# Pairs of vector products as one 2048-column instruction, and a remainder matmul that spans 128 rows

## The chip, the cores and the metric

One Trainium2 chip runs the kernel on its 8 cores, each on 256 of the 2048 samples, with no traffic between cores. The metric is the device time in microseconds of the slowest core. The engines of a core are called PE (TensorE, with PEld for its weight loads), DVE (VectorE), ACT (ScalarE), POOL (GpSimd) and SP, which only issues transfers.

## What is computed

For each sample, 32 embedding rows of 32 values are gathered into `x[b, m, d]`. A compressed interaction network of three layers follows, then a small MLP:

```
e = stack of tbl_f[ids[:, f]]                                # (B, 32, 32)
z0 = relu(einsum('bhd,bmd,ohm->bod', x, x, W0) + b0)         # 128 rows; first 64 are h, the rest "direct"
z1 = relu(einsum('bhd,bmd,ohm->bod', h, x, W1) + b1)         # 128 rows; first 64 are h1, the rest "direct"
z2 = relu(einsum('bhd,bmd,ohm->bod', h1, x, W2) + b2)        # 1 row
z  = sum over d of the direct rows and z2                    # 129 features
y  = relu(relu([z, dense] @ W_top1 + b_top1) @ W_top2 + b_top2) @ W_top3
```

## The kernel before

**Tiling.** A core's 256 samples are 16 chunks of 16 samples; the columns of a chunk are its 16 x 32 = 512 pairs (b, d). The products h·x and x·x lie on 128 partitions: a rotated copy of x (tiles `XE`, `XL`, loaded by DMA from a doubled copy of x in HBM) times a replicated copy of h or x in PSUM (`hrep`, or `pz0` for layer 0). W0 and W1 are rearranged by the host to match the rotations.

**Slots.** The work is a stream of slots. Each slot is one product of 1024 columns (two 512-column tiles) on DVE (`product`, L495 to L501), and then its matmuls into `pz0` (layer 0, for the chunk of the next step) or `pz1` (layer 1, for this step's chunk). A step has ten slots, at positions 0 to 9: two of layer 0 (positions 0 and 1, from `XE`), and eight of layer 1 (2 to 5 from `XE`, 6 to 9 from `XL`). The table `HOW` (L39) gives each slot a letter. `w`: PE multiplies the f32 product as it is, with four passes (L824). `g`: ACT casts the product to a rounded high part `Phi` (L643), POOL subtracts to get the low part `Plo` (L453), and PE does six one-pass matmuls (L818, L819, L834). `v` is as `g` with the subtraction on DVE (L506), and `p` is as `v` with the product in PSUM (`pP`). Most steps read `gwgwgwpwgw`; steps 12 to 14 read `ggwggwpggw`. Products outside PSUM go round a ring `P` of 6 places; a product waits until the slot six places before has been used up (`ring_is_free`).

**Order.** All order is written out by hand, per engine, with semaphores between. PE goes by `TENSOR_ORDER`: the high part of a slot in slot order, low parts some two slots behind, layer 0 with a lag of about one slot. DVE makes the products in slot order, with its other duties pinned to positions. ACT too runs strictly in program order: casts, the copy of x into `pz0` at position 8 (`spread_x`, L658, needed by the next step's first product), the copies of h into `hrep` (L664), `h_out` at position 6 (L673), and others.

**The remainder.** The pairs of features at distance 16, which the rotations leave out, are 16 rows per chunk. Their high part, low part and weights' low part are stacked on 64 rows, so that one matmul of 64 rows per chunk (`x_main`, L838 to L843) closes `pz0`. Odd and even chunks use rows 0 to 63 and 64 to 127 in turn. In each even step, DVE waits for two transfers `XX` (L367), multiplies (`px_product`, L515, after position 1) and, after ACT's cast (L651), writes `PXc` (`px_low`, L524, after position 2). When `x_main` of a chunk is done, ACT's `h_out` writes h; SP, whose queue is in order, then issues the two `hrepS` transfers (L378), the `XX` transfers of the next two chunks where it is their turn (L367), and after these the large ones, `XL` and `XE`.

Of the kernel before, what the change touches and what calls it, by code (L numbers as in the profile page):

```python
# [5 lines left out]
F32 = mybir.dt.float32  # L6
F32R = mybir.dt.float32r
I32 = mybir.dt.int32
ALU = mybir.AluOpType
# [8 lines left out]
T = 512  # L18
SB = T // D
NQ = B // SB  # L20
# [26 lines left out]
SLOT_RING, PART_RING = 6, 7  # L47
EARLY_RING, LATE_RING = 3, 1
DIRECT_RING = 3

HEAD_GATHERS = QUAD * GATHERS
FIRST_STEP_GATHERS_AT = [2, 2, 3, 3]
# [37 lines left out]
SLOTS = [x for q in range(-1, NQ) for x in STEPS[q]]  # L90
# [5 lines left out]
def at_px(step):  # L96
    return 1 if step == -1 else AT_PX


def at_px_low(step):  # L100
    return {-1: 1, 0: 4}.get(step, AT_PX_LOW)
# [6 lines left out]
def vector_lows(n):  # L108

    behind = [SLOTS[n - 1]] if n and SLOTS[n].step == SLOTS[n - 1].step else []  # L110
    if n + 1 == len(SLOTS) or SLOTS[n + 1].step != SLOTS[n].step:
        behind.append(SLOTS[n])
    return [x for x in behind if x.how in "pv"]
# [58 lines left out]
    assert _x.step not in PX_STEPS or _x.step == -1 or _x.how != "p" or not AT_PX <= _x.at <= AT_PX_LOW  # L172


def slot_of(q, kind, at):
    return next(x for x in SLOTS if (x.q, x.kind, x.at) == (q, kind, at))


def ends(q, kind):

    return max((x for x in SLOTS if (x.q, x.kind) == (q, kind)), key=lambda x: x.done)
# [7 lines left out]
def px_rows(q):  # L189

    first = 64 * ((q + 1) % 2)
    return slice(first, first + PX_ROWS)


def px_place(step):

    chunks = PX_STEPS[step]
    return slice(px_rows(chunks[0]).start, px_rows(chunks[-1]).stop), PX_ORDER.index(step) % 2


def build(nc, table, ids, dense_ctx, w0_d, w0x_d, w1_d, w2_d, consts_d, ones_d, spread_d,
          W_top1, b_top1, W_top2, b_top2, W_top3, out):
    ctx = ExitStack()
    with ctx:
        def sb(name, shape, dt=F32):
            return ctx.enter_context(nc.sbuf_tensor(name, shape, dt))

        def ps(name, shape):
            return ctx.enter_context(nc.psum_tensor(name, shape, F32))

        def sem(name):
            return ctx.enter_context(nc.semaphore(name))
# [10 lines left out]
        XE, XL = sb("XE", [128, EARLY_RING, 4, T]), sb("XL", [128, LATE_RING, 4, T])  # L223
# [4 lines left out]
        P = sb("P", [128, SLOT_RING, 2, T])  # L228
        Phi, Plo = sb("Phi", [128, PART_RING, 2, T], F32R), sb("Plo", [128, PART_RING, 2, T], F32R)
        PXhi, PXc = sb("PXhi", [128, T], F32R), sb("PXc", [128, 2, T], F32R)  # L230

        direct = sb("direct", [128, DIRECT_RING, T])
        h1f_rows, h1 = sb("h1f_rows", [128, T]), sb("h1", [128, T], F32R)
# [4 lines left out]
        feat = sb("feat", [128, B])  # L238

        W0hi, W0lo = sb("W0hi", [128, W0_TILES, 128], F32R), sb("W0lo", [128, W0_TILES, 128], F32R)  # L240
        W0x = sb("W0x", [128, 128], F32R)
        W1f = sb("W1f", [128, W1_TILES, 128])
        W1hi, W1lo = sb("W1hi", [128, W1_TILES, 128], F32R), sb("W1lo", [128, W1_TILES, 128], F32R)
        W2hi, W2lo = sb("W2hi", [128, W2_TILES, 128], F32R), sb("W2lo", [128, W2_TILES, 128], F32R)
        W0xhi = sb("W0xhi", [128, 128], F32R)
# [3 lines left out]
        b0t, b1t, b2t, sign_t, minus_t, keep_t, low_t = (consts[:, n:n + 1] for n in range(7))  # L249
# [7 lines left out]
        y, y_last = xrepS[0:1, 0:MLP_BLOCKS[0][1]], xrepS[0:1, MLP_BLOCKS[0][1]:B]  # L257
# [3 lines left out]
                    for n in range(2))  # L261
        w0x = wtz[:, 0:4 * 128].rearrange("p (t n) -> p t n", n=128)
# [3 lines left out]
        pz0, pz1, pV = ps("pz0", [128, T]), ps("pz1", [128, 2, T]), ps("pV", [128, T])  # L266
# [7 lines left out]
        w0_sum, w_hi, w_lo, zeroed = sem("w0_sum"), sem("w_hi"), sem("w_lo"), sem("zeroed")  # L274
# [8 lines left out]
        h_loaded = [sem(f"h_loaded{half}") for half in range(2)]  # L283
        made, hi_ready, low_v, low_g, main_done = (sem("made"), sem("hi_ready"), sem("low_v"), sem("low_g"),
                                                   sem("main_done"))
        px_made, pxhi_ready = sem("px_made"), sem("pxhi_ready")
        z0_done, z0_read, z1_read = sem("z0_done"), sem("z0_read"), sem("z1_read")
        h1_ready, h1lo_ready, direct_used = sem("h1_ready"), sem("h1lo_ready"), sem("direct_used")
        v_done, q_done, z2_sum, z2_ready = sem("v_done"), sem("q_done"), sem("z2_sum"), sem("z2_ready")
# [15 lines left out]
        def products_at(x):  # L305
            return pP[:, :, :] if x.how == "p" else P[:, x.place % SLOT_RING, :, :]
# [168 lines left out]
        def _(dve):  # L475
            def ring_is_free(x):
                if x.how != "p" and x.place >= SLOT_RING:
                    old = IN_SBUF[x.place - SLOT_RING]
                    if old.how == "w":
                        dve.wait_ge(main_done, old.done)  # L480
                    else:
                        dve.wait_ge(low_sem[old.how], old.low)

            def factors(x):
                if x.kind == "L1":
                    dve.wait_ge(hrep_ready, 2 * x.q + x.half + 1)
                    other = hrep[:, x.half, :]
                else:
                    dve.wait_ge(xrep_ready, x.q + 1)
                    other = pz0[:, :]  # L490
                rotated, loaded, value = rotations_of(x)
                dve.wait_ge(loaded, value)
                return rotated, other

            def product(x):  # L495
                if x.how == "p" and x.psum_free:
                    dve.wait_ge(low_v, x.psum_free)
                ring_is_free(x)
                rotated, other = factors(x)
                nc.vector.tensor_tensor(products_at(x), rotated, other.unsqueeze(1).broadcast_to([128, 2, T]),  # L500
                                        ALU.mult).then_inc(made, 1)  # L501
# [15 lines left out]
            def px_low(step):  # L517

                rows, r = px_place(step)
                n = PX_ORDER.index(step)  # L520
                dve.wait_ge(pxhi_ready, n + 1)
                if n >= 2:
                    dve.wait_ge(z0_done, PX_STEPS[PX_ORDER[n - 2]][-1] + 1)
                nc.vector.scalar_tensor_tensor(PXc[rows, r, :], pP[rows, 0, :], low_t[rows, :],  # L524
                                               PXhi[rows, :].bitcast(F32), ALU.mult, ALU.subtract).then_inc(low_v, 1)
# [6 lines left out]
            def direct_sum(q):  # L532
# [3 lines left out]
                else:  # L536
                    dve.wait_ge(z1_last, 1)
                nc.vector.tensor_reduce(feat[:, SB * q:SB * q + SB],
                                        direct[:, q % DIRECT_RING, :].rearrange("p (b d) -> p b d", d=D),
                                        AX.X, ALU.add).then_inc(direct_used, 1)  # L540

            def z2_product(k):
                if k >= 1:
# [13 lines left out]
            nc.vector.memset(hT_rows[H:128, :], 0.0)  # L557
            nc.vector.memset(h1f_rows[H:128, :], 0.0)
            nc.vector.memset(W2f[H:128, :], 0.0)
            nc.vector.memset(z2m[:, :, :, :, :], 0.0).then_inc(zeroed, 1)  # L560


# [7 lines left out]
            dve.wait_ge(w_hi, 2)  # L570
            nc.vector.tensor_tensor(W0lo[:, :, :], w0a, W0hi[:, :, :].bitcast(F32), ALU.subtract).then_inc(w_lo, 1)
            dve.wait_ge(w0_sum, 4)
            nc.vector.scalar_tensor_tensor(W0x[:, :], W0xhi[:, :].bitcast(F32), keep_t, w0x[:, 3, :],
                                           ALU.mult, ALU.add).then_inc(w_lo, 1)

            def w1_low():
                dve.wait_ge(w_hi, 3)
                dve.wait_ge(w1_loaded, 16)
                nc.vector.tensor_tensor(W1lo[:, :, :], W1f[:, :, :], W1hi[:, :, :].bitcast(F32),
                                        ALU.subtract).then_inc(w_lo, 1)  # L580
# [4 lines left out]
                nc.vector.tensor_tensor(W2lo[:, :, :], w2, W2hi[:, :, :].bitcast(F32), ALU.subtract).then_inc(w_lo, 1)  # L585

            w1_low()
            for n, x in enumerate(SLOTS):
                q = x.step
                product(x)  # L590
                for y in vector_lows(n):
                    low_part(y)
                if q in PX_STEPS and x.at == at_px(q):
                    px_product(q)
                if q in PX_STEPS and x.at == at_px_low(q):
                    px_low(q)
                if (q, x.at) == (1, 1):
                    w2_low()
                if q >= QUAD + 1 and q % QUAD == 1 and x.at == AT_Z2:
                    z2_product(q // QUAD - 1)  # L600
                if q >= 1 and x.at == AT_H1LO:
                    h1_low(q - 1)
                if q >= 1 and x.at == AT_DIRECT:
                    direct_sum(q - 1)

            def z1_direct_last():
                q = NQ - 1
                dve.wait_ge(main_done, ends(q, "L1").done)
                dve.wait_ge(direct_used, q - DIRECT_RING + 1)
                nc.vector.tensor_scalar(direct[H:128, q % DIRECT_RING, :], pz1[H:128, q % 2, :], b1t[H:128, :], 0.0,  # L610
                                        ALU.add, ALU.max).then_inc(z1_last, 1)
# [10 lines left out]
            first, end = MLP_BLOCKS[-1]  # L622
# [13 lines left out]
        def _(act):  # L636
# [38 lines left out]
            def z0_direct(q):  # L675
                act.wait_ge(z0_done, q + 1)
                if q >= DIRECT_RING:
                    act.wait_ge(direct_used, q - DIRECT_RING + 1)
                nc.scalar.activation(direct[0:H, q % DIRECT_RING, :], pz0[H:128, :], ACT.Relu,
# [114 lines left out]
        def _(pe):  # L794
# [43 lines left out]
            def x_main(q):  # L838

                n = PX_TURN[q]  # L840
                pe.wait_ge(low_v, PX_LOW[PX_ORDER[n]][1])
                nc.tensor.matmul(pz0[:, :], W0x[px_rows(q), :], PXc[px_rows(q), n % 2, :], start=False,  # L842
                                 stop=True).then_inc(z0_done, 1)  # L843

            def spread_first_h():
# [134 lines left out]
            for part, x in TENSOR_ORDER:  # L980
                q = x.step
# [86 lines left out]
```

## Time and profile before

| | us |
|---|---|
| median of 3 runs (lowest, highest) | 325.93 (323.6, 327.74) |
| the profiled execution, its own time | 324.23 |
| its span on the slowest core, core 1 | 322.4 |
| spans of the eight cores | 316.3 to 322.4 |
| PE busy, share of the span | 303.1, 94% |
| DVE busy | 261.9, 81% |
| POOL busy | 221.5, 69% |
| ACT busy | 184.4, 57% |

The profiled execution took 1.8 us more than its longest span. Busy time counts an engine as busy while an instruction of its own runs. Matmuls overlap one another, and the profile's start of a matmul that follows an f32 one lies a little ahead of its passes, which then shows as a longer duration: distances between starts tell more than durations.

### The profile page before, as it was taken

What the parts mean: (1) busy time and instruction counts of PE and PEld (TensorE: products, weight loads), DVE (VectorE), ACT (ScalarE), POOL (GpSimd) and SP (SyncE); (2) the same over time, 40 slices, a digit from 0 to 9 for tenths busy, and PEclk for the clock granted to TensorE, in tenths of its full rate; (3) what the DMA queues carried; (4) which work ended last, traced back from release to release, by engine and by line L of the source; (5) the groups of instructions that cost most, each with busy time, mean ns of one, the idle gap of its engine ahead of it and who ended that gap; (6) DMA issues with size and microseconds to landing.
All of it is one profiled execution on the core that took longest, in us unless ns stands there. A gap on an engine that the chain in (4) does not pass through costs nothing.

```text
span 322.4 us, 3474 instructions; the slowest of 8 cores (316.3 to 322.4 us)
## 1 busy us (share of the span) xinstructions
PE 303.1 (94%) x1045; PEld 190.4 (59%) x1045; DVE 261.9 (81%) x261; ACT 184.4 (57%) x255; POOL 221.5 (69%) x133
## 2 busy tenths in 40 slices
PE   0596899999999999999999999999998999999997
PEld 0484345556565565655666566556664767666766
DVE  2707697989996999599998996899969996978361
ACT  1303244637675677466675674767737787856532
POOL 2825760797698669777987698489875896962500
PEclk9999699999999999999999999999999999999997
DMA  6286778794798666864968394948582838070000
GB/s 169 79 177 171 199 229 226 222 256 166 143 284 212 257 158 239 181 261 78 355 144 321 66 318 84 328 84 294 119 262 108 245 128 218 5 194 11 2 0 0
DMA packets 25895, 56.36 MB, mean 175 GB/s; under 512 B 5235, under 2 KB 11140, under 8 KB 23700
## 3 DMA queue, kind: packets, MB, share of 16 engines
q1 hardware_dynamic: 23172, 53.35, 54.9%
q0 software_dynamic: 2048, 1.05, 3.8%
q10 hardware_dynamic: 656, 1.74, 1.9%
q8 instruction: 8, 0.13, 0.2%
q14 instruction: 11, 0.09, 0.1%
HBM read 46.16 MB, written 2.10 MB: 150 GB/s over the span
## 4 chain that ended last, share of the span: by engine, by line
PE 81%; issue 7%; DMA 5%; DVE 2%; ACT 2%; SPq 1%; DVEq 0%; ACTq 0%
PE pz L824 36%; PE pz L818 12%; PE pz L834 12%; PE pz L819 11%; DMA XE<-x 3%; DMA XX<-x 2%; PE pz L842 2%; PE pV L867 1%; PE pV L866 1%; DVE pP L515 1%; PE pz L935 1%; PE pz L955 1%; DVE P L500 1%; PE pV L876 1%; ACT Phi L643 1%
## 5 line engine op out<-in xcount | busy, mean ns | idle before, releaser
L453 POOL TENSOR_TENSOR Plo<-P,Phi 128x1024 fp32r<-128x1024 f32 x65 | 156.1, 2410 | 55.0 <-ACT Phi L643 53.5
L824 PE MATMUL pz<-P,W1f 128*128 128x512 f32 x228 | 109.8, 608 | 1.5 <-issue 1.3
L643 ACT CAST Phi<-P 128x1024 fp32r<-128x1024 f32 x70 | 73.1, 1048 | 38.1 <-DVE P L500 34.8
L446 POOL DMA_INDIRECT XG<-in_table,ids_t x64 | 65.2, 1019 | 26.2 <-issue 10.0
L500 DVE TENSOR_TENSOR P<-XE,hrep 128x1024 f32<-128x1024 f32 x61 | 71.6, 1212 | 2.9 <-issue 2.8
L818 PE MATMUL pz<-Phi,W1lo 128*128 128x512 f32 x142 | 71.3, 502 | 0.7 <-ACT Phi L643 0.7
L824 PEld LDWEIGHTS pz<-P,W1f 128*128 128x128 f32 x228 | 43.3, 193 | 39.6 <-issue 35.3
L500 DVE TENSOR_TENSOR P<-XL,hrep 128x1024 f32<-128x1024 f32 x49 | 58.3, 1212 | 0.0
L819 PE MATMUL pz<-Phi,W1hi 128*128 128x512 f32 x142 | 56.1, 395 | 0.0
L500 DVE TENSOR_TENSOR P<-XE,pz 128x1024 f32<-128x1024 f32 x31 | 36.6, 1218 | 12.7 <-PE pz L834 7.9
L834 PE MATMUL pz<-Plo,W1hi 128*128 128x512 f32 x142 | 45.6, 420 | 0.0
L818 PEld LDWEIGHTS pz<-Phi,W1lo 128*128 128x128 f32 x142 | 26.8, 188 | 16.0 <-issue 10.1
L819 PEld LDWEIGHTS pz<-Phi,W1hi 128*128 128x128 f32 x142 | 26.8, 189 | 12.6 <-issue 8.4
L834 PEld LDWEIGHTS pz<-Plo,W1hi 128*128 128x128 f32 x142 | 26.4, 189 | 8.7 <-issue 3.7
L643 ACT CAST Phi<-pP 128x1024 fp32r<-128x1024 f32 x19 | 19.2, 1012 | 14.0 <-DVE pP L500 11.8
L973 PE MATMUL pz<-W0hi 128*128 128x512 f32 x53 | 15.2, 453 | 12.0 <-ACT W0hi L740 12.0
L824 PE MATMUL pz<-P,hid 128*128 128x512 f32 x56 | 26.0, 592 | 0.0
L506 DVE TENSOR_TENSOR Plo<-pP,Phi 128x1024 fp32r<-128x1024 f32 x19 | 23.2, 1222 | 2.0 <-ACT Phi L643 1.8
L651 ACT CAST PXhi<-pP 128x512 fp32r<-128x512 f32 (+1 forms) x10 | 5.8, 584 | 26.2 <-DVE pP L515 20.8
L973 PEld LDWEIGHTS pz<-W0hi 128*128 128x128 f32 x53 | 11.7, 225 | 14.9 <-ACT W0hi L740 12.0
L515 DVE TENSOR_TENSOR pP<-XX 128x512 f32<-128x512 f32 (+1 forms) x10 | 10.7, 1068 | 9.6 <-DMA XX<-x 9.5
L500 DVE TENSOR_TENSOR pP<-XL,hrep 128x1024 f32<-128x1024 f32 x15 | 18.3, 1220 | 0.0
(102 smaller groups left out, 293.6 us busy)
## 6 DMA issues: line engine op xcount, KB each, us to landing
XE<-x SPq DMA_DIRECT2D x32, 512.0 KB, 8.5
XL<-x SPq DMA_DIRECT2D x16, 1024.0 KB
hrepS<-hT_rows SPq DMA_DIRECT2D x30, 256.0 KB
xrepS<-x SPq DMA_DIRECT2D x16, 256.0 KB
XX<-x SPq DMA_DIRECT2D x16, 192.0 KB
x<-XG SPq DMA_DIRECT2D x32, 64.0 KB
W1f<-in_w ACTq DMA_DIRECT2D x1, 1024.0 KB, 7.8
XG<-in_table,ids_t POOLq DMA_INDIRECT x64
```

The lines of the kernel that those rows point to most:

```text
L446: nc.gpsimd.indirect_dma_start(XG[:, c, D * b:D * b + D], None, table, bass.IndirectOffsetOnAxis(ap=idx[:, n:n + 1], axis=0)).then_inc(xg_ ...
L453: nc.gpsimd.tensor_tensor(Plo[:, r, :, :], products_at(x), Phi[:, r, :, :].bitcast(F32), ALU.subtract).then_inc(low_g, 1)
L500: nc.vector.tensor_tensor(products_at(x), rotated, other.unsqueeze(1).broadcast_to([128, 2, T]), ALU.mult).then_inc(made, 1)
L506: nc.vector.tensor_tensor(Plo[:, r, :, :], products_at(x), Phi[:, r, :, :].bitcast(F32), ALU.subtract).then_inc(low_v, 1)
L515: nc.vector.tensor_tensor(pP[rows, 0, :], XX[rows, 0, :], XX[rows, 1, :], ALU.mult).then_inc(px_made, 1)
L643: nc.scalar.copy(Phi[:, (x.part - 1) % PART_RING, :, :], products_at(x)).then_inc(hi_ready, 1)
L818: nc.tensor.matmul(acc, lo_w[:, first + t, :], Phi[:, r, t, :], start=begins and t == 0, stop=False)
L819: nc.tensor.matmul(acc, hi_w[:, first + t, :], Phi[:, r, t, :], start=False, stop=False)
L824: last = nc.tensor.matmul(acc, whole_w[:, first + t, :], whole[:, t, :], start=begins and t == 0, stop=t == 1 and x.kind == "L1" and x is ...
L834: last = nc.tensor.matmul(acc, hi_w[:, first + t, :], Plo[:, r, t, :], start=False, stop=t == 1 and x.kind == "L1" and x is ends(x.q, "L1"))
L842: nc.tensor.matmul(pz0[:, :], W0x[px_rows(q), :], PXc[px_rows(q), n % 2, :], start=False, stop=True).then_inc(z0_done, 1)
L973: nc.tensor.matmul(pz1[:, 0, :], W0hi[:, 0, :], W0hi[:, :, :].rearrange("p t n -> p (t n)"), start=True, stop=True)
```

## The change

Two things are done.

First, in steps 2 to 14 two neighbouring slots of a step whose first position is even, neither of which is `p`, and whose two ring places lie side by side, are made by one DVE instruction of 2048 columns. It waits for both ring places, then for both factors. It reads four 512-column tiles and the same replicated factor four times over, and adds 2 to the semaphore `made`. By the rule `in_pair`, this holds for 41 pairs: ten at positions 0 and 1, nine at 2 and 3 (steps 2, 4, 5, 6, 8, 10, 12, 13, 14), eleven at 4 and 5, and eleven at 8 and 9 (steps 2, 4 and 6 to 14). In nearly all of them the first slot is a `g` and the second a `w`. The subtractions and other duties that stood between the two slots' products now come behind the pair.

Second, `x_main` uses all 128 rows: `W0x` has one tile per parity of the chunk, with zeros in the other 64 rows, and the moving side is the whole of `PXc`. For that, DVE clears `W0x` (256 columns) and `PXc` (1024 columns) in the opening, writes the weights in two halves, and two early `px_low` wait for the clearing.

```diff
+PAIRED = (2, NQ - 1)
...
+def in_pair(n):
+    if n + 1 == len(SLOTS):
+        return False
+    x, y = SLOTS[n], SLOTS[n + 1]
+    return (PAIRED[0] <= x.step < PAIRED[1] and x.at % 2 == 0 and (x.step, x.at + 1) == (y.step, y.at)
+            and "p" not in (x.how, y.how) and x.place % SLOT_RING + 1 < SLOT_RING)
...
-        W0x = sb("W0x", [128, 128], F32R)
+        W0x = sb("W0x", [128, 2, 128], F32R)
...
+            def both_products(x, y):
+                ring_is_free(x)
+                ring_is_free(y)
+                _, other = factors(x)
+                factors(y)
+                tile, r = (XE, x.q % EARLY_RING) if x.u < 2 else (XL, x.q % LATE_RING)
+                first = x.place % SLOT_RING
+                nc.vector.tensor_tensor(P[:, first:first + 2, :, :].rearrange("p a t n -> p (a t) n"), tile[:, r, :, :],
+                                        other.unsqueeze(1).broadcast_to([128, 4, T]), ALU.mult).then_inc(made, 2)
...
                 dve.wait_ge(pxhi_ready, n + 1)
+                if n < 2:
+                    dve.wait_ge(px_cleared, 1)
...
+            nc.vector.memset(W0x[:, :, :].bitcast(F32), 0.0)
             nc.vector.memset(z2m[:, :, :, :, :], 0.0).then_inc(zeroed, 1)
...
             dve.wait_ge(w0_sum, 4)
-            nc.vector.scalar_tensor_tensor(W0x[:, :], W0xhi[:, :].bitcast(F32), keep_t, w0x[:, 3, :],
-                                           ALU.mult, ALU.add).then_inc(w_lo, 1)
+            dve.wait_ge(zeroed, 2)
+            for half in range(2):
+                rows = slice(64 * half, 64 * half + 64)
+                last = nc.vector.scalar_tensor_tensor(W0x[rows, half, :], W0xhi[rows, :].bitcast(F32), keep_t[rows, :],
+                                                      w0x[rows, 3, :], ALU.mult, ALU.add)
+            last.then_inc(w_lo, 1)
...
             w1_low()
+            nc.vector.memset(PXc[:, :, :].bitcast(F32), 0.0).then_inc(px_cleared, 1)
             for n, x in enumerate(SLOTS):
                 q = x.step
-                product(x)
+                if in_pair(n):
+                    both_products(x, SLOTS[n + 1])
+                elif not (n and in_pair(n - 1)):
+                    product(x)
...
-                nc.tensor.matmul(pz0[:, :], W0x[px_rows(q), :], PXc[px_rows(q), n % 2, :], start=False,
+                nc.tensor.matmul(pz0[:, :], W0x[:, (q + 1) % 2, :], PXc[:, n % 2, :], start=False,
                                  stop=True).then_inc(z0_done, 1)
```

## Rows read from the trace of the kernel before

**Rows 1.** Spans of the cores: core, span, mean granted TensorE clock.
```profile
core 7: 321.7 us, clock 0.989
```

**Rows 2.** The page, part 1: busy us, share of the span, instructions.
```profile
PE 303.1 (94%) x1045; PEld 190.4 (59%) x1045; DVE 261.9 (81%) x261; ACT 184.4 (57%) x255; POOL 221.5 (69%) x133
```

**Rows 3.** The page, part 4: the chain that ended last, by engine.
```profile
PE 81%; issue 7%; DMA 5%; DVE 2%; ACT 2%; SPq 1%; DVEq 0%; ACTq 0%
```

**Rows 4.** Groups by shape, core 1: xcount | busy us, mean ns | idle before.
```profile
L643 ACT CAST Phi<-P 128x1024 fp32r<-128x1024 f32 x70 | 73.1, 1048 | 38.1 <-DVE P L500 34.8 <-PE pz L824 2.2 <-issue 0.5
L500 DVE TENSOR_TENSOR P<-XE,hrep 128x1024 f32<-128x1024 f32 x61 | 71.6, 1212 | 2.9 <-issue 2.8
...
L529 DVE TENSOR_TENSOR h<-pz,h 64x512 fp32r<-64x512 f32 x15 | 10.3, 684 | 0.5
...
L658 ACT COPY pz<-xrepS 128x512 f32<-128x512 f32 x16 | 9.4, 585 | 7.1 <-DMA xrepS<-x 7.0
...
L579 DVE TENSOR_TENSOR W1lo<-W1f,W1hi 128x2048 fp32r<-128x2048 f32 x1 | 2.3, 2293 | 0.8 <-ACT W1hi L743 0.8
...
L555 DVE MEMSET XX<- 32x1024 f32 x1 | 0.9, 912 | 0.3 <-issue 0.3
```

**Rows 5.** Timeline of PE, core 1, two stretches: start us, us, instruction.
```profile
129.95 0.63 PE L834 MATMUL pz<-Plo,W1hi 128*128 128x512 f32 x2
130.42 1.88 PE L824 MATMUL pz<-P,W1f 128*128 128x512 f32 x4
131.73 0.80 PE L818 MATMUL pz<-Phi,W1lo 128*128 128x512 f32 x1
...
210.84 0.62 PE L834 MATMUL pz<-Plo,W0hi 128*128 128x512 f32 x2
211.39 0.50 PE L842 MATMUL pz<-PXc,W0x 64*128 64x512 f32 x1
211.81 1.98 PE L824 MATMUL pz<-P,W1f 128*128 128x512 f32 x4
213.24 0.79 PE L818 MATMUL pz<-Phi,W1lo 128*128 128x512 f32 x1
```

**Rows 6.** Timeline of the weight loads, core 1: the remainder matmul's.
```profile
211.38 0.18 PEld L842 LDWEIGHTS pz<-PXc,W0x 64*128 64x128 f32 x1 [0.36 <-issue]
```

**Rows 7.** Timelines of DVE, core 1, into step 12, and of PE at its end.
```profile
233.38 2.35 DVE L500 TENSOR_TENSOR P<-XE,pz 128x1024 f32<-128x1024 f32 x2
238.95 2.15 DVE L515 TENSOR_TENSOR pP<-XX 128x512 f32<-128x512 f32 x1 [3.21 <-DMA XX<-x]
241.01 1.21 DVE L500 TENSOR_TENSOR P<-XE,hrep 128x1024 f32<-128x1024 f32 x1
...
242.36 1.52 PE L824 MATMUL pz<-P,W1f 128*128 128x512 f32 x3
```

**Rows 8.** Timelines of ACT and PE, core 1: three slots, cast and first matmul.
```profile
73.88 1.05 ACT L643 CAST Phi<-P 128x1024 fp32r<-128x1024 f32 x1
75.31 0.80 PE L818 MATMUL pz<-Phi,W1lo 128*128 128x512 f32 x1
...
140.12 1.05 ACT L643 CAST Phi<-P 128x1024 fp32r<-128x1024 f32 x1
142.42 0.80 PE L818 MATMUL pz<-Phi,W1lo 128*128 128x512 f32 x1
...
279.05 1.05 ACT L643 CAST Phi<-P 128x1024 fp32r<-128x1024 f32 x1
280.47 0.50 PE L818 MATMUL pz<-Phi,W1lo 128*128 128x512 f32 x1
```

**Rows 9.** The same on core 7, position 2 of step 10.
```profile
206.85 1.05 ACT L643 CAST Phi<-P 128x1024 fp32r<-128x1024 f32 x1
208.04 0.47 PE L818 MATMUL pz<-Phi,W1lo 128*128 128x512 f32 x1 [0.76 <-ACT Phi L643]
```

**Rows 10.** Waits of core 1: in total, times, longest us.
```profile
DVE pP L500 <- DMA XE<-x: 8.5, 1, 8.5
```

More of the change, by code:

```diff
@@ L285, in build @@
                                                    sem("main_done"))
-        px_made, pxhi_ready = sem("px_made"), sem("pxhi_ready")
+        px_made, pxhi_ready, px_cleared = sem("px_made"), sem("pxhi_ready"), sem("px_cleared")
         z0_done, z0_read, z1_read = sem("z0_done"), sem("z0_read"), sem("z1_read")
```

## The prediction

> **What bounds the kernel now.** I read the page's busy times first: PE is busy for 94% of the span, DVE for 81% [rows 2]. The chain of waits comes next: 81% of it is PE, 2% each DVE and ACT, 5% transfers [rows 3]. So in the stream PE sets the pace, and DVE time as such is not what the kernel lacks. The timelines then show how far ahead of PE the other engines are, since PE feels a later product once that lead is used up. I call lead the time from the end of a slot's cast (or product, for a `w`) to the moment at which PE takes it. PE also needs some 0.14 us after a cast when it is starved: in step 10 of core 7 the cast ends at 207.90 and PE, idle for 0.76 us, starts at 208.04 [rows 9]. And the recorded start of a matmul behind an f32 one is early by 0.4 us, the excess of its 0.80 over 0.40 us, as in step 2's slot [rows 8].
>
> **The remainder matmul.** Without it, from a pair of low-part matmuls over four f32 ones to the next slot PE needs 131.73 - 129.95 = 1.78 us. With it in between, the same stretch is 213.24 - 210.84 = 2.40 us [rows 5]. The matmul thus costs 0.62 us. A 512-column one-pass matmul of 128 rows costs half of what two take, (130.42 - 129.95)/2 = 0.235 us [rows 5], so 0.385 us of it is owed to something else. The rows show to what: the loads of the neighbours run under the matmul ahead of them, while the load of the 64-row tile starts only at 211.38, after the load engine sat idle for 0.36 us, and together with its own matmul [rows 6]; the next instruction starts 0.42 us later rather than 0.23. Both changes of shape, into 64 rows and out, stop the early load. With 128 rows on both sides I expect neither. There are 16 such matmuls, one a chunk. The first stands in the opening, where PE waits for DVE anyway. Gain: 15 x 0.385 = 5.8 us, all on PE, thus on the path. Its bounds are 0 (if the load isn't what costs) and 16 x 0.39 = 6.2 us. The Trainium skill, in "TensorEngine Tiling (Array Packing)", section "Key Properties", says that changing the tiling mode drains the engine; the trace agrees, with 0.62 instead of 0.235 us.
>
> **The joined products, DVE's own time.** One product takes 1212 ns, and 2048 columns took 2293 ns in the one instruction of that size [rows 4]. Back to back, two of 1024 take 2.35 us [rows 7], so a pair saves 0.06 us, and 41 pairs 2.4 us. As PE is the bound and DVE waits for others in places, I cost this at nothing for PE, with 0.1 us a step of added lead.
>
> **The joined products, when they are ready.** The second product of a pair is ready as before, the first 2293 - 1212 = 1.08 us later [rows 4]. Its cast, low part and matmuls come that much later. Nothing is lost where the lead exceeds 1.08 us, plus 0.2 us by which PE now arrives earlier after a shorter remainder matmul. So I look for the leads.
> - The usual case, position 2 of step 6: the cast ends at 141.17, PE starts at 142.42, lead 1.25 - 0.14 + 0.40 = 1.5 us [rows 8]. It holds: 0.
> - Step 2, position 2, behind the wait for `XX`: 75.31 - 74.93 = 0.38, lead 0.38 - 0.14 + 0.40 = 0.64 us [rows 8]. PE stalls 1.28 - 0.64 = 0.6 us. Step 4 is of the same build, and I price it alike: 0.6.
> - Step 12, position 2: `XX` lands late (3.21 us of wait, and L515 takes 2.15 us, where L529 does as many columns in 0.68), the product ends at 242.22, and PE starts 0.14 us behind it, at 242.36, as a starved PE does. Lead 0 [rows 4, 7]. Stall 1.2 us.
> - Step 14, position 4: cast to 280.10, PE at 280.47 with 0.1 us of excess: lead 0.37 - 0.14 + 0.10 = 0.33 us [rows 8]. PE is here a whole 0.39 earlier: stall 1.08 + 0.39 - 0.33 - 0.1 = 1.0 us.
>
> These don't repay each other. The `XX` transfers are issued behind `h_out`, which waits for the remainder matmul of the step before; so whatever stalls PE in one step moves the next round. Core 1: 0.6 + 0.6 + 1.2 + 1.0 = 3.4 us lost against 5.8 gained, 2.4 us shorter.
>
> The metric goes by the slowest core, and core 7 is only 0.7 us shorter at 321.7 us [rows 1]. There position 2 of step 10 has no lead at all [rows 9]; I count steps 2, 8, 10 and 12 as of this kind at 1.2 us each (an estimate from this one and step 12 of core 1), step 4 at 0.6 and step 14 at 1.0: 6.4 us lost, 0.6 us longer. Cores with few late `XX` keep about 4 us. The slowest core is the one with late transfers, so the kernel as a whole gains less than core 1's sum: between -2.4 and +0.6 us I take -1.2. A pair also waits for its second ring place and its second factor before it begins, up to one product (1.13 us) sooner than now; where the leads are long DVE runs ahead and can wait, and where they are short the ring is free, so I cost this at 0, with 1.1 us a place as the other end.
>
> **The opening.** Cleared are 1024 and 256 columns, 0.9 us and a quarter of it [rows 4], and one more small instruction is issued, 1.5 us in all. DVE waits 8.5 us there for the first `XE` [rows 10], so they cost nothing; uncovered they would cost the 1.5. The first two `px_low` wait for a clearing that lies before them on the same engine.
>
> **Sum.** The profiled execution took 324.23 us over a span of 322.4, 1.7 us (0.5%) below the median 325.93. From the median: 325.93 - 1.2 = **324.7 us**. Its own range runs from -3 to +1 us, 323 to 327.
>
> **Rivals.**
> - **The remainder's gain comes whole (320.1 us).** For it: the usual lead exceeds 1.08 us, and how late `XX` lands can differ in each run. Against: the slowest core is the one with zero leads. 325.93 - 5.8 = 320.1.
> - **The x copy is late at the step's end (330 us).** This ends on the other side. Position 8's cast must precede ACT's `spread_x`, on which the next step's first product waits. Today, counted from product 8's end, cast and copy take 1.05 + 0.59 = 1.64 us while DVE does product 9 and `h1_low`, 1.13 + 0.68 = 1.81 us [rows 4]: hidden. With 8 and 9 joined, DVE has only the 0.68 left and waits 0.95 us. It happens in steps 2, 4, 6, 8, 10 and 12 (7 and 11 have a low part in between; 9 and 13 wait for PE anyhow): 5.7 us of DVE. DVE has room: 94% less 81% of 322.4 us over 16 steps are 2.6 us a step at most [rows 2]. So it decides where the room was already used up by late transfers. If four fifths reach PE on the slowest core beside core 7's +0.6: 325.93 + 0.6 + 4.6 = 331; with half, 329. I take 330.
> - **128 rows change nothing for PE (329 us).** If the cost lies in the wait for `PXc` or in the switch of PSUM target, 5.8 us fail and the 3.4 stay: 325.93 + 3.4 = 329.3. Against: the load is late though `PXc` is ready long before. The Trainium skill, "TensorE: Matmul & The Clock Gate", section "LDWEIGHTS (loading the stationary operand)", says that a load of 32 rows takes as long as one of 128; by that alone the change would give nothing.
>
> **Chances.** Forecast 0.50, whole gain 0.24, late x copy 0.17, no gain for PE 0.09. The range takes in the rivals' centres but for the far end of the late copy: 319.5 to 330.5. The ends of 2% (6.5 us, about what a measurement of this kernel can tell from no change) are 319.4 and 332.4. Above the whole gain there is only DVE's 2.4 us: faster by over 2% gets 0.06, slower by over 2% 0.07 from the tail of the late copy, the rest 0.87.
>
> **What would show it.** In the profile after: L842 with 128 rows, starting 0.23 us after the matmul ahead and followed 0.23 us later, 16 times. L500 with 2048 columns 41 times at 2.29 us. New idle time of PE, about 1 us a piece, at position 2 behind late `XX` and at position 4 of step 14, released by ACT's cast or DVE. Waits of DVE for `pz` L658 in even steps would speak for the second rival. I would be wrong if PE stalls at usual leads, or if `XX` lands at other moments than now.

## The result

The changed kernel takes 322.86 us (median of 20 runs) against 325.00 us of the kernel before (median of 20). The ratio is 0.9938, with a 95% interval from 0.9914 to 0.9962: 2.0 us shorter. Forecast were 1.2 us less, with 3 us less to 1 us more as the forecast's own range, and 324.7 us. The forecast counted from 325.93 us, the median of three runs; from 325.00 the same 1.2 us give 323.8. So the difference lies inside that range, while 322.86 us lies 0.1 us below its lower end of 323. Ratios leave out executions in which cores ran at a lower granted clock and took longer, and so all first runs of the last four experiments, on a chip where the kernel before took 339.2 us and the four kernels 337.1 to 338.8.

The page of the changed kernel, of core 7, has these lines where the page before has [rows 2] and [rows 3]:

```profile
span 321.0 us, 3480 instructions; the slowest of 8 cores (311.0 to 321.0 us)
...
PE 298.2 (93%) x1045; PEld 191.3 (60%) x1045; DVE 260.7 (81%) x223; ACT 183.2 (57%) x255; POOL 220.1 (69%) x133
...
PEclk9999989997999999999999999999999999999996
...
PE 56%; DMA 15%; DVE 10%; issue 8%; ACT 4%; SPq 3%; POOL 2%; DVEq 1%; ACTq 0%
```

PE has 4.9 us less of busy time, and the chain that ends last runs over PE for only 56% of the span, where it was 81%. A quarter of it now lies with transfers and DVE. One slice of the granted clock, the tenth (72 to 80 us), has a 7; the page before has only nines after the opening.

The spans of the eight cores tell more:

```profile
core 0: 312.7 us, clock 0.988
core 1: 320.1 us, clock 0.982
core 2: 311.0 us, clock 0.983
core 3: 320.4 us, clock 0.981
core 4: 320.7 us, clock 0.978
core 5: 312.8 us, clock 0.990
core 6: 312.4 us, clock 0.989
core 7: 321.0 us, clock 0.981
```

Before, all cores lay between 316.3 and 322.4 us. Now four lie at 311 to 313 and four at 320 to 321. The time of a run is that of the slowest, so most of what the four shorter cores gained doesn't show in it.

The four long cores are one of each pair of neighbours: 0 and 1, 2 and 3, 4 and 5, 6 and 7. That holds in all 19 executions of the changed kernel that are counted; which of the two is the long one differs from execution to execution. On the mean the shorter core of a pair takes 312.3 us and the longer 319.2. For the kernel before it is 317.0 and 321.7 (12 executions, taken with the first experiments below), and for the changed kernel without joined products, the first experiment below, 312.4 and 316.5 (5 executions). So the 128-row remainder gave both cores some 5 us, and the joined products took 2.7 us back from the longer core of a pair and nothing from the shorter. Why one of two neighbours lags, no run here shows.

**The remainder matmul.** PE's timeline on core 7 around it, to be held against [rows 5]:

```profile
111.32 0.62 PE L865 MATMUL pz<-Plo,W0hi 128*128 128x512 f32 x2
111.78 0.40 PE L873 MATMUL pz<-PXc,W0x 128*128 128x512 f32 x1
112.02 1.45 PE L855 MATMUL pz<-P,W1f 128*128 128x512 f32 x3
```

And its weight load, to be held against [rows 6]:

```profile
111.55 0.19 PEld L873 LDWEIGHTS pz<-PXc,W0x 128*128 128x128 f32 x1
```

The load runs from 111.55 to 111.74 us, under the matmul ahead. The remainder starts 0.23 us behind that one and is followed after 0.24 us; it was 0.32 and 0.42 us, and another 0.1 us was lost one instruction later (from 211.81 to 213.24 it is 1.43 us, from 130.42 to 131.73 only 1.31). A load of 64 rows took 0.18 us and one of 128 rows takes 0.19, so the number of rows did not matter to the load itself, as the Trainium skill has it in "TensorE: Matmul & The Clock Gate", section "LDWEIGHTS (loading the stationary operand)". What mattered is the moment at which it could start. The Trainium skill says that a change of tiling mode drains TensorE ("TensorEngine Tiling (Array Packing)", section "Key Properties"). The trace agrees with that: with the shape kept, the load starts under the matmul ahead, and the matmul takes 0.24 us in place of 0.62. The old remainder also went back and forth between rows 0 to 63 and 64 to 127; the padding removed that too, and no run tells the two apart.

What this is worth over the stream can be read from the first and the last remainder of the stream on a core without a stall of PE in between, before (core 4) and after (core 2):

```profile
41.26 0.50 PE L842 MATMUL pz<-PXc,W0x 64*128 64x512 f32 x1
...
273.98 0.50 PE L842 MATMUL pz<-PXc,W0x 64*128 64x512 f32 x1
```

```profile
41.46 0.80 PE L873 MATMUL pz<-PXc,W0x 128*128 128x512 f32 x1
...
269.22 0.40 PE L873 MATMUL pz<-PXc,W0x 128*128 128x512 f32 x1
```

The 14 steps between took 232.7 us and take 227.8 us. The recorded start at 41.46 is 0.4 us early (its duration is 0.80 instead of 0.40), so the stretch is 227.4 us: 5.3 us less on these two cores, or 0.38 us a step. The term of 0.385 us a remainder holds.

**The joined products.** Three groups of core 7, each with its count | busy us, mean ns | idle before:

```profile
L512 DVE TENSOR_TENSOR P<-XE,hrep 128x2048 f32<-128x2048 f32 x20 | 45.5, 2278 | 0.7 <-ACT hrep L695 0.7
...
L512 DVE TENSOR_TENSOR P<-XL,hrep 128x2048 f32<-128x2048 f32 x11 | 25.1, 2277 | 0.0
...
L512 DVE TENSOR_TENSOR P<-XE,pz 128x2048 f32<-128x2048 f32 x10 | 22.9, 2288 | 12.8 <-ACT pz L689 12.6
```

They are 20 + 11 + 10 = 41 instructions of 2.28 us, as expected. The idle time in the last line, 12.6 us of waiting for ACT's copy of x, is what the second rival described; on this core the kernel before had 0.7 us of it.

Where PE loses time is position 2 of step 2. These are rows of the timelines of DVE, ACT and PE on core 7, one behind the other (start us, us, instruction, and in brackets the idle time before it and what ended it):

```profile
71.45 1.00 DVE L535 TENSOR_TENSOR pP<-XX 128x512 f32<-128x512 f32 x1 [3.15 <-DMA XX<-x]
72.36 2.28 DVE L512 TENSOR_TENSOR P<-XE,hrep 128x2048 f32<-128x2048 f32 x1
...
74.72 1.04 ACT L674 CAST Phi<-P 128x1024 fp32r<-128x1024 f32 x1 [1.11 <-DVE P L512]
...
72.06 1.88 PE L855 MATMUL pz<-P,hid 128*128 128x512 f32 x4
75.91 0.47 PE L849 MATMUL pz<-Phi,W1lo 128*128 128x512 f32 x1 [1.98 <-ACT Phi L674]
```

`XX` lands late, the joined product holds its first half back until 74.64, and PE stands idle for 2.0 us. By the distances between starts it loses 0.16 us more than the brackets show: from 72.06 to 75.91 it is 3.85 us, where an undisturbed core needs 1.31 and the early recorded start another 0.40. Stalls are counted in this way from here on, so this one is 2.1 us. Then the clock falls. The busy time by stretch on that core (stretch, its length, PE, PEld, DVE, ACT, POOL, then the granted clock and the transfers' share and GB/s):

```profile
74.00:76.00 2.00, 0.09 (x1) 0.12 (x2) 2.00 (x3) 1.27 (x2) 0.15 (x1) 1.00 1.02 405
76.00:78.00 2.00, 2.00 (x7) 1.58 (x8) 2.00 (x2) 1.46 (x3) 2.00 (x1) 0.69 0.59 205
78.00:80.00 2.00, 2.00 (x4) 0.91 (x3) 1.99 (x3) 1.91 (x3) 1.84 (x3) 0.50 0.00 0
80.00:82.00 2.00, 2.00 (x8) 1.31 (x7) 2.00 (x3) 1.64 (x3) 1.84 (x2) 0.96 0.29 37
```

Shortly after the stall, once PE has run a few matmuls at full speed, the granted clock is 0.50, which is 1.2 GHz, the lower of its two levels, until a little after 80 us. The missing clock in the last three stretches adds up to (0.31 + 0.50 + 0.04) x 2 = 1.7 us of PE's full speed. Cores 1, 3, 4 and 7 have this stall, of 2.1 to 2.5 us, and a fall of the clock with it (on core 4 it begins just before PE resumes); these are the four cores at 320 to 321 us. But the stall and the clock are not all that sets them apart. They were behind before it: the second remainder matmul starts at 43.0 us on their mean and at 40.6 on that of the four others. At the fifth, behind the stall, it is 94.8 against 88.2. So of a lag of 6.6 us, 2.4 date from the opening and 4.2 from the stall and the clock.

### The profile page after: what moved, and what is told of

Same layout as the page of the kernel before. It is cut to its first block, busy times and chain, and to the rows that moved or that the text cites. A ratio compares the mean times of both kernels' runs of the same rounds, so it can differ in the third digit from the quotient of the medians.

```text
span 321.0 us, 3480 instructions; the slowest of 8 cores (311.0 to 321.0 us)
## 1 busy us (share of the span) xinstructions
PE 298.2 (93%) x1045; PEld 191.3 (60%) x1045; DVE 260.7 (81%) x223; ACT 183.2 (57%) x255; POOL 220.1 (69%) x133
## 3 DMA queue, kind: packets, MB, share of 16 engines
q0 software_dynamic: 2048, 1.05, 3.6%
## 4 chain that ended last, share of the span: by engine, by line
PE 56%; DMA 15%; DVE 10%; issue 8%; ACT 4%; SPq 3%; POOL 2%; DVEq 1%; ACTq 0%
PE pz L855 23%; PE pz L865 9%; PE pz L849 8%; PE pz L850 8%; DMA XX<-x 6%; DVE P L512 4%; DMA XG<-in_table,ids_t 3%; DMA XE<-x 3%; DVE P L520 3%; POOL XG L456 2%; DMA ids_t<-in_ids 1%; SPq L388 1%; ACT Phi L674 1%; DMA hrepS<-hT_rows 1%; DVE pP L520 1%
## 5 line engine op out<-in xcount | busy, mean ns | idle before, releaser
L855 PE MATMUL pz<-P,W1f 128*128 128x512 f32 x228 | 107.4, 597 | 2.0 <-DVE P L520 1.4
L456 POOL DMA_INDIRECT XG<-in_table,ids_t x64 | 64.0, 999 | 23.8 <-issue 9.1
L849 PE MATMUL pz<-Phi,W1lo 128*128 128x512 f32 x142 | 69.7, 491 | 2.5 <-ACT Phi L674 2.3
L512 DVE TENSOR_TENSOR P<-XE,hrep 128x2048 f32<-128x2048 f32 x20 | 45.5, 2278 | 0.7 <-ACT hrep L695 0.7
L512 DVE TENSOR_TENSOR P<-XE,pz 128x2048 f32<-128x2048 f32 x10 | 22.9, 2288 | 12.8 <-ACT pz L689 12.6
L520 DVE TENSOR_TENSOR P<-XL,hrep 128x1024 f32<-128x1024 f32 x27 | 32.4, 1211 | 0.0
L855 PE MATMUL pz<-P,hid 128*128 128x512 f32 x56 | 27.5, 621 | 3.0 <-DVE P L520 3.0
L520 DVE TENSOR_TENSOR P<-XE,hrep 128x1024 f32<-128x1024 f32 x21 | 24.8, 1214 | 3.6 <-PE hrep L881 2.6
L512 DVE TENSOR_TENSOR P<-XL,hrep 128x2048 f32<-128x2048 f32 x11 | 25.1, 2277 | 0.0
L855 PEld LDWEIGHTS pz<-P,hid 128*128 128x128 f32 x56 | 11.1, 200 | 13.7 <-issue 12.8
```

Source lines behind the costliest of these rows:

```text
L456: nc.gpsimd.indirect_dma_start(XG[:, c, D * b:D * b + D], None, table, bass.IndirectOffsetOnAxis(ap=idx[:, n:n + 1], axis=0)).then_inc(xg_ ...
L512: nc.vector.tensor_tensor(P[:, first:first + 2, :, :].rearrange("p a t n -> p (a t) n"), tile[:, r, :, :], other.unsqueeze(1).broadcast_to ...
L849: nc.tensor.matmul(acc, lo_w[:, first + t, :], Phi[:, r, t, :], start=begins and t == 0, stop=False)
L855: last = nc.tensor.matmul(acc, whole_w[:, first + t, :], whole[:, t, :], start=begins and t == 0, stop=t == 1 and x.kind == "L1" and x is ...
```

## Experiments

All kernels ran in the same way, against the kernel before on the same chip.

**Without any joined product.** Only the remainder is left of the change.

```diff
-PAIRED = (2, NQ - 1)
+PAIRED = (NQ, NQ)
```

> The changed kernel without any joined product: the remainder matmul has 128 rows, all products are 1024 columns. My theory (the remainder gives 15 x 0.385 = 5.8 us on PE's path, the joined products give back part of it): 5.8 us shorter than before, ratio 0.982 (0.979 to 0.986), and shorter than the changed kernel (0.994) by 1.2%. Rival 'the joined products cost nothing on PE': the ratio of the changed kernel, 0.994, since then 2 us is all that the remainder is worth. In the trace my theory wants no idle stretch of PE near 1 us or more between 50 and 290 us on most cores, and no fall of the granted clock there.

Measured: 0.986 (0.9833 to 0.9887), 4.5 us shorter. The joined products thus cost, and the rival by which the remainder alone is worth only 2 us falls. The ratio lies at the upper end of what I expected: 5.8 us on PE's path became 4.5. The reason is in the trace. At position 2 of step 2 PE waits for the cast here too, on all eight cores, 0.5 to 0.7 us longer than an undisturbed PE would; this is core 7:

```profile
71.90 0.47 PE L849 MATMUL pz<-Phi,W1lo 128*128 128x512 f32 x1 [0.57 <-ACT Phi L674]
```

On the slowest core, core 6 at 318.9 us, DVE waits 6.4 us for `XX` in all. No core has a fall of the clock in the stream. So a faster PE runs into the transfers without any pair too, but more gently; the longest stall, on core 5 at step 8, is 1.9 us.

**Only the joined products**, with the remainder left at 64 rows: the kernel before, with `in_pair`, `both_products` and the loop of the diff, and nothing else.

> The kernel before with the joined products alone: the remainder matmul stays at 64 rows, nothing more is cleared. My theory: slower than before by about what the changed kernel falls short of the remainder's gain, 5.8 - 2.0 = 3.8 us, ratio 1.012 (1.006 to 1.018). Rival 'joined products save DVE's fixed cost and that reaches the time': 0.993 to 1.000. A third, that the losses only come when PE arrives earlier: 1.000 to 1.005.

Measured: 1.0086 (1.0062 to 1.011), 2.8 us longer. Together with the 4.5 us of the run before this gives 1.7 us shorter; the two together gave 2.0. So the two parts add up, nearly. By itself, joining the products makes this kernel slower, and it does so with the old remainder too, so the third expectation (1.000 to 1.005) falls with the second. The shorter core of a pair takes 317.6 us on the mean and the longer 323.5, where it was 317.0 and 321.7: here too the longer one pays more.

**No pairs at positions 2 and 3**, where `XX` is waited for.

```diff
-    return (PAIRED[0] <= x.step < PAIRED[1] and x.at % 2 == 0 and (x.step, x.at + 1) == (y.step, y.at)
+    return (PAIRED[0] <= x.step < PAIRED[1] and x.at in (0, 4, 8) and (x.step, x.at + 1) == (y.step, y.at)
```

> The changed kernel with pairs at positions 0/1, 4/5 and 8/9 only; positions 2 and 3, behind the wait for XX, are two products again. If what the joined products cost is the late first product at position 2 behind late XX (with the fall of the clock that follows the longest stall, at step 2), most of the loss goes: ratio 0.984 (0.981 to 0.988). If the loss is spread over all pairs by their number (9 of 41 are here): 0.991 to 0.993. If it is the late copy of x at the step's end (position 8/9): as the changed kernel, 0.994.

Measured: 0.9938 (0.9914 to 0.9962), the same as with these pairs. In the trace no core has a fall of the clock in the stream, and the longest stall at step 2 is down to 1.4 us. But four cores have it and a fifth has 1.1 us, each with a second of 0.5 us four microseconds later, at the pair at 4 and 5. The expectation that this one position holds most of the loss is refuted. What is spared there must be lost elsewhere; the ratio doesn't tell where.

**Pairs from step 3 on.**

```diff
-PAIRED = (2, NQ - 1)
+PAIRED = (3, NQ - 1)
```

> The changed kernel with pairs from step 3 on; step 2 has none. In the changed kernel's trace four cores of eight stall PE for 2.1 to 2.5 us at step 2, and their granted clock is at 0.5 for 3.4 us right after; they are the four cores that are 8 us longer than the rest. If this one place sets the slowest core, the ratio is 0.985 (0.981 to 0.988), hardly worse than without any pair. If the cost is spread over the steps: 0.992 to 0.994.

Measured: 0.9909 (0.9879 to 0.9938), between the two expectations, with an interval that reaches into both. The stalls at step 2 are at most 0.7 us, as without pairs. But core 4, the slowest of this run with 319.7 us, has one of 3.2 us at step 8, with the same fall of the clock behind it:

```profile
170.00:174.00 4.00, 1.53 (x4) 0.38 (x2) 4.00 (x4) 1.69 (x3) 1.79 (x2) 1.00 0.95 353
174.00:178.00 4.00, 3.42 (x8) 2.69 (x9) 4.00 (x3) 3.37 (x5) 3.35 (x2) 0.57 0.02 6
```

Step 2 is the most frequent place of the loss, not its only one.

**Two instructions, one late signal.** The waits stay ahead of the first, and nothing is joined; both products are told of behind the second.

```diff
-                nc.vector.tensor_tensor(P[:, first:first + 2, :, :].rearrange("p a t n -> p (a t) n"), tile[:, r, :, :],
-                                        other.unsqueeze(1).broadcast_to([128, 4, T]), ALU.mult).then_inc(made, 2)
+                for z in (x, y):
+                    rotated, _ = factors(z)
+                    last = nc.vector.tensor_tensor(products_at(z), rotated,
+                                                   other.unsqueeze(1).broadcast_to([128, 2, T]), ALU.mult)
+                last.then_inc(made, 2)
```

> The changed kernel, but each pair is two instructions of 1024 columns again, with all waits ahead of the first and one signal for both, behind the second. If lateness of the first product is what the pairs cost: ratio 0.993 to 0.997, as the changed kernel (0.994) or a little more. If the long instruction as such costs: 0.986, as without pairs.

Measured: 0.9933 (0.9899 to 0.9968), the changed kernel's 0.9938 again.

**Two instructions, a signal each.** The same, with `.then_inc(made, 1)` on both.

> As the run before, but each of the two products gives its own signal. Left of the pair are the waits ahead of the first and the moved px_low and subtractions. If lateness is the cause: 0.986 (0.983 to 0.989). If the earlier waits or the moved duties are the cause: 0.992 to 0.995.

Measured: 0.9861 (0.9814 to 0.9909), the ratio of the kernel without any pair (0.986). This kernel and the one with the late signal differ in nothing but the moment at which the first product is told of. Their intervals still overlap, between 0.9899 and 0.9909, and this one rests on four counted runs. But each falls on the value that lateness had foretold, and the changed kernel and the one without pairs are apart by the same step with intervals that don't touch (0.9833 to 0.9887 and 0.9914 to 0.9962). So the cost is the late first product, 0.7 to 0.8% of the time. The long instruction, the earlier waits and the moved duties show no share of it; one below some 0.4% could not be told here. How the two look at position 2 of step 2, first with the late signal (core 0), then with a signal each (core 0):

```profile
72.37 2.34 DVE L512 TENSOR_TENSOR P<-XE,hrep 128x1024 f32<-128x1024 f32 x2
75.99 0.47 PE L850 MATMUL pz<-Phi,W1lo 128*128 128x512 f32 x1 [2.56 <-ACT Phi L675]
```

```profile
73.46 2.34 DVE L512 TENSOR_TENSOR P<-XE,hrep 128x1024 f32<-128x1024 f32 x2
75.95 0.47 PE L849 MATMUL pz<-Phi,W1lo 128*128 128x512 f32 x1 [0.55 <-ACT Phi L674]
```

From the start of the products to PE it is 3.62 us in the one and 2.49 us in the other. The difference of 1.13 us is one product, back to back. (The wait of PE differs by more, as `XX` came later against PE in the first.) Not every core of the second kernel was spared: PE of core 3 stood still for 2.4 us at the same place, so the late signal is not the only way into such a stall.

**No pairs at positions 8 and 9.**

```diff
-    return (PAIRED[0] <= x.step < PAIRED[1] and x.at % 2 == 0 and (x.step, x.at + 1) == (y.step, y.at)
+    return (PAIRED[0] <= x.step < PAIRED[1] and x.at in (0, 2, 4) and (x.step, x.at + 1) == (y.step, y.at)
```

> The changed kernel with pairs at 0/1, 2/3 and 4/5 only. If the copy of x that comes late behind the pair at 8/9 reaches PE: 0.989 to 0.992. If it is hidden behind PE's work: 0.994, as the changed kernel.

Measured: 0.9909 (0.9878 to 0.994). This is within what the late copy of x would give, but the interval reaches the changed kernel's own ratio: inconclusive on the time. On the mechanism the trace is plain. DVE's waits for the copy on core 7, changed kernel and then this one:

```profile
DVE P L512 <- ACT pz L689: 12.6, 7, 3.7
```

```profile
DVE P L512 <- ACT pz L689: 4.2, 2, 3.8
```

Two of the seven waits remain; over the eight cores it is 3.8 to 7.7 us in place of 7.8 to 12.7. But on cores 1, 2 and 7 PE now stands still for 1.2 to 1.3 us at position 2 of step 4, where the changed kernel lost 0.6 us at most, and on cores 1 and 2 again at step 8, where it lost nothing. This is core 1 at step 4:

```profile
110.69 0.47 PE L849 MATMUL pz<-Phi,W1lo 128*128 128x512 f32 x1 [1.09 <-ACT Phi L674]
```

So part of what the earlier copy of x frees may be lost again at the joined products behind `XX`; that is not tested by itself.

**No pairs, and half of `XX` earlier.** From the kernel without pairs; SP issues the first of the two `XX` transfers before `XL` and `XE`, the second where it was.

```diff
             for q in range(NQ):
+                if q >= 1 and q + 1 in PX_STEPS:
+                    load_px(PX_STEPS[q + 1][0])
                 if q:
                     load_late(q)
...
                 if q + 1 in PX_STEPS:
-                    for chunk in PX_STEPS[q + 1]:
+                    for chunk in PX_STEPS[q + 1][q >= 1:]:
                         load_px(chunk)
```

> The kernel without pairs, and SP issues the first of the two XX transfers of a round at the start of its turn, ahead of XL and XE. If XX's landing holds back the rest of the 5.8 us: 0.982 to 0.985, waits of L537 for XX under 2 us in all where the kernel without pairs had 2 to 6. If other loads are as late: 0.986.

Measured: 0.9818 (0.9777 to 0.986), 5.9 us shorter, the median at 319.94 us. It beats both kernels, and is the best that was run. Against the kernel without pairs (0.986) the intervals overlap, so this step by itself is likely rather than shown. The waits for `XX` on the slowest core, 6.4 us without the early transfer (core 6) and 0.9 with it (core 6 too), fell, if one core of each run is held against the other, as expected:

```profile
DVE pP L535 <- DMA XX<-x: 6.4, 4, 2.8
```

```profile
DVE pP L537 <- DMA XX<-x: 0.9, 2, 0.6
```

No core waits more than 1.4 us for `XX` there. In exchange `XL`, now issued behind an `XX`, is waited for longer: 5.8 us in all on core 0 and 6.8 on core 2, where without the early transfer it is at most 3.4 us. PE still stands still once on each of these two, for 1.8 us at step 8 and 2.0 at step 10.

## Why the prediction was right, and where not

- **Sign, size, range.** The time went down by 2.0 us, 1.2 were forecast. The sum was made of a gain and a loss of several microseconds each. The gain was read rightly from rows. In the loss, errors made up for each other: core 7 was priced at 6.4 us, and its trace has 2.1 at step 2, 1.7 for the clock, and 0.5, 0.6 and 0.4 at steps 4, 12 and 14, together 5.3 us. That is near, but over other places than forecast, and this part is luck.
- **The remainder matmul: 0.385 us each, 5.8 us in all.** Right in its mechanism and its size on PE: 0.38 us a step in the trace. Only 4.5 us of it reach the time when it is done alone. I had set this 5.8 against losses at the joined products only; the 1.3 us that a faster PE loses to the transfers by itself were not a term of the sum. The rival in which 128 rows change nothing fell: the wait for `PXc` and the switch of PSUM target that it named are still there, and the gain came.
- **The joined products lose 3.4 us on core 1 (up to 6.4 on core 7).** Measured as time: 2.8 us alone, 2.5 us on top of the remainder (4.5 less 2.0). The cause that I gave, a first product that comes 1.08 us late, is the one that the pair of experiments with two signals confirmed. The usual lead held, as forecast: at position 2 of step 6 PE goes on with 0.1 us or less lost on all cores.
- **The places.** Step 2 was priced at 0.6 to 1.2 us. It took 2.1 to 2.5 us of PE's time on four cores and nothing on the four others. This term was mis-sized. By the comparisons above 1.1 us of it is the pair, and 0.7 us stands there without pairs too. The rest, up to 0.7 us, came with `XX`: on core 7 its product ended 12.4 us after `h_out` began, against 11.7 us on core 7 of the kernel without pairs. Why it was later I can't say from these runs. Steps 8 and 10, priced at 1.2 us each on core 7, took nothing on any core; the missing lead that core 7 of the kernel before showed at step 10 did not return. Steps 4, 12 and 14 stalled by 0.4 to 0.6 us, where they stalled at all, and 0.6 to 1.2 were given.
- **The clock.** That a stall could bring the granted clock down was in no term of the sum. In the changed kernel's trace it adds 1.7 us to each of the four stalls of step 2. How much of the median it makes up isn't settled: without pairs at 2 and 3 no core has such a fall, and the ratio is the same.
- **"The slowest core gains least."** Right. Between the two profiled executions the slowest core went from 322.4 to 321.0 us, while core 5 gained 8.1 us. Core numbers mislead here, as the longer core of a pair is now one and now the other. By pairs, the shorter core took 317.1 us on the mean and takes 312.2, and the longer 321.4 and 320.6.
- **The late copy of x.** A rival with 0.17. Its waits came: 7.8 to 12.7 us of DVE a core where there were 0.7 to 3.9. That four fifths or a half of the 5.7 us would reach PE is not borne out; without these pairs the ratio is 0.9909 instead of 0.9938, which is 0.9 us and within the noise.
- **DVE's own saving of 2.4 us costed at nothing.** The kernel with two instructions and one late signal, which has lost it, and the changed kernel don't differ (0.9933 and 0.9938). Right, as far as such a difference can be told.
- **The other terms at nothing.** The earlier waits for ring place and factor are kept in the kernel with a signal each, whose ratio is that of the kernel without pairs: right. For the opening no run was made; the second remainder starts at 42.7 us on the mean of the eight cores before and at 41.8 after, so nothing speaks for a loss there.

## What to carry to other kernels

Where one engine is the bound, a longer instruction on another saved nothing here, and it held back its first half: price it as lateness, one instruction's length at each place where the lead is shorter, and look for those places behind waits for transfers. A matmul of 64 rows amid ones of 128 cost 0.62 us instead of 0.23 here, so padding with zeros to the neighbours' shape paid off at once. And when the bound engine gets faster, look at once for which transfer it then runs into; here one moved issue brought the gain from 4.5 to 5.9 us, though the two intervals overlap. Look at the spans of all cores, too: where one of two neighbours is always the longer, a change that helps only the shorter is worth nothing.

## What was not expected of the hardware

The granted clock fell in the midst of the stream to the lower of its levels, behind single stalls. In the traces, the four stalls of 2.1 to 2.5 us on cores of the changed kernel at step 2 and the one of 3.2 us above had some 3.4 us at 0.50 behind them or, on core 4, beginning with their end. So had four more of 2.0 to 2.4 us in other runs: with only the joined products (core 4), without pairs at 8 and 9 (core 5), and with a signal each (cores 3 and 7). Stalls of up to 1.9 us had none. Not each of the longer ones did: with the late signal three cores stood still for 2.4 to 2.7 us at step 2, and three cores of three other runs for 2.0 to 2.5 us, and kept their clock. The windows of core 0 with the late signal, with columns as above:

```profile
74.00:76.00 2.00, 0.01 (x1) 0.04 (x1) 2.00 (x3) 1.20 (x2) 0.08 (x1) 1.00 0.98 386
76.00:80.00 4.00, 4.00 (x14) 2.63 (x15) 3.98 (x5) 3.30 (x5) 3.83 (x3) 1.00 0.17 56
```

So a stall's length alone, as the trace gives it, doesn't decide, and what does stays open.

Nor was it expected that the neighbours 0 and 1, 2 and 3, 4 and 5, and 6 and 7 differ as they do: by 6.9 us on the mean of the 19 counted executions of the changed kernel, with one long core in each pair every time.
